# Attention scores: long and short units alternate row by row, on two PSUM pairs and one single bank, with two banks for transposes

## The edit

The rows are no longer taken unit after unit: two units of the order (7 and 0, 6 and 1, 5 and 2, 4 and 3) form a pair, and their rows alternate, one long, one short. The long rows (5 to 8 key tiles) go to the two pairs of banks in turn and each waits for the exponential four rows back; the short rows (1 to 4 key tiles) all go to one single bank and wait for the exponential two rows back. The transposes of queries, keys and probabilities share two banks where they had three. The queries of both units of a pair are now planned for the same nominal time. The number and the shapes of the instructions are the same.

```diff
--- before.py
+++ after.py
@@ -512,11 +512,12 @@
 
 
 
     GROUPS = 2
     TILES = (7, 0, 6, 1, 5, 2, 4, 3)
     SETTLE = 26.0
     V_LAG = 15.0
-    RINGS = 3
+    RINGS = 2
 
     def __init__(self):
         self.units = [(gi, tt) for gi in range(self.GROUPS) for tt in self.TILES]
@@ -527,20 +528,21 @@
         self.first_job = [self.jobs.index((v, 0)) for v in range(self.UNITS)]
         self.last_job = [self.jobs.index((v, tt)) for v, (_, tt) in enumerate(self.units)]
         self.KITEMS = self.GROUPS * 4
+        self.rows = [(2 * w + s, h) for w in range(self.UNITS // 2) for h in range(GROUP) for s in range(2)]
+        self.last_row = [max(n for n, (u, _) in enumerate(self.rows) if u == v) for v in range(self.UNITS)]
 
         row_cost = lambda tt: 2.0 * (1 + tt // CHUNK) + 0.5
         job_cost = 2.0 + 4 * 0.3
         rows_total = sum(GROUP * row_cost(tt) for _, tt in self.units)
         self.period = rows_total + self.JOBS * job_cost
         share = self.period / rows_total
-        starts, at = [], 0.0
-        for _, tt in self.units:
-            starts.append(at)
-            at += GROUP * row_cost(tt) * share
-        starts.append(at)
-        row_at = [starts[n // GROUP] + n % GROUP * row_cost(self.units[n // GROUP][1]) * share for n in range(self.ROWS)]
+        row_at, at = [], 0.0
+        for v, _ in self.rows:
+            row_at.append(at)
+            at += row_cost(self.units[v][1]) * share
+        starts = [row_at[v // 2 * 2 * GROUP] for v in range(self.UNITS)]
         step = self.period / self.JOBS
-        first = max(starts[v + 1] + self.SETTLE - self.first_job[v] * step for v in range(self.UNITS))
+        first = max(row_at[self.last_row[v]] + self.SETTLE - self.first_job[v] * step for v in range(self.UNITS))
         job_at = [first + k * step for k in range(self.JOBS)]
         per_group = self.UNITS // self.GROUPS
         q_at = [starts[v] - 14.0 for v in range(self.UNITS)]
@@ -604,7 +606,7 @@
         GROUPS, UNITS, ROWS, JOBS, KITEMS = plan.GROUPS, plan.UNITS, plan.ROWS, plan.JOBS, plan.KITEMS
         PER_GROUP = UNITS // GROUPS
         NG = B * HKV // GROUPS
-        S_RING, Q_RING, PT, Y_RING = 2, 4, 8, 4
+        Q_RING, PT, Y_RING = 4, 8, 4
         PROBS = JOBS // GROUPS
 
         q_sb, k_sb = staging.q, staging.k
@@ -622,7 +624,8 @@
         y_both = sb("y_both", [P, Y_RING, BANK])
         y_low = sb("y_low", [DH, Y_RING, BANK])
         y_sb = sb("y_sb", [DH, Y_RING, BANK])
-        ps_s = [bank(f"ps_s{i}", 2) for i in range(S_RING)]
+        ps_long = [bank(f"ps_s{i}", 2) for i in range(2)]
+        ps_short = bank("ps_s2")
         ps_t = [bank(f"ps_t{i}") for i in range(plan.RINGS)]
         ps_o = bank("ps_o")
 
@@ -647,10 +650,13 @@
         y_stored = [sem(f"y_stored{i}") for i in range(Y_RING)]
 
         def width(n):
-            return (plan.units[n // GROUP][1] + 1) * P
+            return (plan.units[plan.rows[n][0]][1] + 1) * P
+        def scores_of(n):
+            return ps_long[n // 2 % 2] if n % 2 == 0 else ps_short
 
         def probabilities(of, n):
-            v, h = n // GROUP, n % GROUP
+            v, h = plan.rows[n]
             slot = plan.first_job[v] % PROBS
             return of[:, slot:slot + plan.units[v][1] + 1, h, :]
 
@@ -751,14 +757,14 @@
                         turn.wait(pe, pT_lo_ready, JOBS, k)
 
             def scores(it, n):
-                v, h = n // GROUP, n % GROUP
+                v, h = plan.rows[n]
                 gi, tt = plan.units[v]
                 if h == 0:
                     it.wait(pe, q_ready, UNITS, v)
                     if v % PER_GROUP == 0:
                         it.wait(pe, k_ready, KITEMS, 4 * gi + 3)
-                it.wait(pe, exp_done, ROWS, n - S_RING)
-                out = ps_s[n % S_RING]
+                it.wait(pe, exp_done, ROWS, n - (4 if n % 2 == 0 else 2))
+                out = scores_of(n)
                 banks = 1 + tt // CHUNK
                 for m in range(banks):
                     first = m * BANK
@@ -790,7 +796,7 @@
             def transpose_p(it, k):
                 v, j = plan.jobs[k]
                 if j == 0:
-                    it.wait(pe, p_normed, ROWS, GROUP * v + GROUP - 1)
+                    it.wait(pe, p_normed, ROWS, plan.last_row[v])
                 wait_bank(it, "transpose", k)
                 for h in range(GROUP):
                     last = nc.tensor.transpose(ps_t[plan.bank("transpose", k)][:, h * P:(h + 1) * P].bitcast(F32R),
@@ -828,16 +834,16 @@
         def _(act):
             def copy_queries(it, v):
                 it.wait(act, q_transposed, UNITS, v)
-                it.wait(act, s_done, ROWS, GROUP * (v - Q_RING + 1) - 1)
+                it.wait(act, s_done, ROWS, plan.last_row[v - Q_RING] - (ROWS if v < Q_RING else 0))
                 nc.scalar.activation(qT[:, v % Q_RING].rearrange("p h k -> p (h k)"), ps_t[plan.bank("queries", v)][:], ACT.Copy)\
                     .then_inc(q_ready, 1)
 
             def exponential(it, n):
-                v = n // GROUP
+                v, h = plan.rows[n]
                 it.wait(act, max_ready, ROWS, n)
-                if n % GROUP == 0:
+                if h == 0:
                     it.wait(act, p_transposed, JOBS, plan.last_job[v] - JOBS // GROUPS)
-                nc.scalar.activation(probabilities(prob, n), tiles(ps_s[n % S_RING][:, 0:width(n)], n), ACT.Exp,
+                nc.scalar.activation(probabilities(prob, n), tiles(scores_of(n)[:, 0:width(n)], n), ACT.Exp,
                                      bias=neg_max[:, n:n + 1], accum_out=row_sum[:, n:n + 1]).then_inc(exp_done, 1)
 
             def split_high(it, k):
@@ -866,7 +872,7 @@
         def _(dve):
             def maximum(it, n):
                 it.wait(dve, s_done, ROWS, n)
-                nc.vector.tensor_reduce(neg_max[:, n:n + 1], ps_s[n % S_RING][:, 0:width(n)], axis=AX.X, op=ALU.max,
+                nc.vector.tensor_reduce(neg_max[:, n:n + 1], scores_of(n)[:, 0:width(n)], axis=AX.X, op=ALU.max,
                                         negate=True).then_inc(max_ready, 1)
 
             def reciprocal(it, m):
```

## The computation

```
def _L0_attn_ref(x, Wq, Wk, Wv, Wo):          # x: 4 x 1024 x 1024 f32, H=16, HKV=4, DH=64, GROUP=4
    q = (x @ Wq).reshape(b, t, H, DH);  k, v = ...reshape(b, t, HKV, DH)
    q, k = _apply_rope(q, ...), _apply_rope(k, ...)
    qg = q.reshape(b, t, HKV, GROUP, DH)
    att = jnp.einsum('bthgd,bshd->bhgts', qg, k) / np.float32(np.sqrt(DH))
    att = jnp.where(causal, att, -jnp.inf)
    att = jax.nn.softmax(att, axis=-1)
    y = jnp.einsum('bhgts,bshd->bthgd', att, v).reshape(b, t, d)
    return y @ Wo
...
x = _layernorm(x + _L0_attn_ref(...));  x = _layernorm(x + _L0_xattn_ref(...));  x = _layernorm(x + _L0_ffn_ref(...))
```

## The kernel as it stood

| | |
|---|---|
| median of three executions | 2724.52 us (2723.76 to 2727.03) |
| the profiled execution | 2725.81 us, span 2724.0 us |
| PE busy, whole span | 2506.3 us (92%) |
| DVE, ACT, POOL busy | 1685.8, 1264.5, 897.9 us |
| 900 to 1300 us (inside attention): PE busy | 354.0 us of 400 |
| same stretch: DVE, ACT, POOL busy | 304.5, 316.9, 202.2 us |
| same stretch: granted TensorE clock | 1.00, then 0.98 |

### One profiled run, no edit

One profiled execution on the slowest core, in us unless ns is written; L12 is line 12 of the kernel. 1 busy time (PEld: TensorE's weight loads), 2 busy tenths in 40 slices (PEclk: granted clock), 3 DMA queues, 4 the chain that ended last, 5 costly groups with the idle time before them and its releaser, 6 DMA issues. The chain is left out here.

```text
span 2724.0 us, 42399 instructions
## 1 busy us (share of the span) xinstructions
PE 2506.3 (92%) x13753; PEld 1983.7 (73%) x13769; DVE 1685.8 (62%) x2765; ACT 1264.5 (46%) x2395; POOL 897.9 (33%) x1042
## 2 busy tenths in 40 slices
PE   8999999979899898898889988999989999999797
PEld 6888888857677676676667766888867878787543
DVE  4333333357777777777777776744435655655698
ACT  3111111138888787777878872201023232321298
POOL 1222222225555455555455551211101101010297
PEclk9999999989999999999999998999988999999899
DMA  5333335333333333433333235434321222212255
GB/s 189 124 124 124 123 123 170 109 98 93 88 92 88 87 90 89 100 86 93 90 87 88 71 86 187 180 129 162 123 93 47 88 75 82 81 62 78 101 217 208
DMA packets 218603, 301.16 MB, mean 111 GB/s; under 512 B 78624, under 2 KB 134176, under 8 KB 218400
## 3 DMA queue, kind: packets, MB, share of 16 engines
q1 hardware_dynamic: 218400, 298.63, 35.3%
HBM read 164.37 MB, written 117.44 MB: 103 GB/s over the span
## 5 line engine op out<-in xcount | busy, mean ns | idle before, releaser
L908 POOL TENSOR_SCALAR prob<-prob,factor 128x640 f32<-128x640 f32 (+7 forms) x512 | 376.6, 746 | 516.5 <-DVE factor L874 516.5
L878 DVE TENSOR_TENSOR pT_lo<-ps_t,pT_hi 128x512 fp32r<-128x512 f32 x576 | 397.3, 690 | 172.8 <-ACT pT_hi L846 163.6
L767 PE MATMUL ps_s<-kT,qT 128*128 128x512 f32 (+2 forms) x1536 | 395.5, 366 | 86.1 <-ACT prob L840 84.9
L869 DVE TENSOR_REDUCE neg_max<-ps_s 128x1 f32<-128x640 f32 (+7 forms) x512 | 384.4, 751 | 78.1 <-PE ps_s L769 60.4
L767 PEld LDWEIGHTS ps_s<-kT,qT 128*128 128x128 f32 x1536 | 272.3, 191 | 184.9 <-ACT prob L840 130.3
L846 ACT ACTIVATE pT_hi<-ps_t 128x512 fp32r<-128x512 f32 x576 | 344.0, 597 | 134.2 <-PE ps_t L796 127.8
L840 ACT ACTIVATE prob<-ps_s,neg_max 128x640 f32<-128x640 f32 (+7 forms) x512 | 379.4, 744 | 20.1 <-DVE neg_max L869 19.3
L796 PE MATMUL ps_t<-ident_r,prob_words 128*128 128x128 f32 x2304 | 290.0, 249 | 13.9 <-issue 13.8
L809 PE MATMUL ps_o<-pT_hi,v_sb 128*128 128x512 f32 x576 | 271.5, 471 | 11.7 <-ACT y_both L851 9.4
L796 PEld LDWEIGHTS ps_t<-ident_r,prob_words 128*128 128x128 f32 x2304 | 236.9, 141 | 31.0 <-issue 14.5
L373 ACT ACTIVATE split<-rot 128x1536 fp32r<-128x1536 f32 x32 | 47.6, 1489 | 442.9 <-POOL rot L466 442.9
(11 more groups left out here) (170 smaller groups left out, 4409.7 us busy)
## 6 DMA issues: line engine op xcount, KB each, us to landing
qkv<-split SPq DMA_DIRECT2D x32, 1536.0 KB, 6.3
q_sb<-qkv SPq DMA_DIRECT2D x128, 256.0 KB, 2.7
x_in<-x SPq DMA_DIRECT2D x64, 512.0 KB, 3.3
x_in<-in_x SPq DMA_DIRECT2D x32, 512.0 KB, 6.9
k_sb<-qkv SPq DMA_DIRECT2D x64, 256.0 KB, 4.6
y_low<-y_both SPq DMA_DIRECT2D x128, 128.0 KB, 2.3
yT<-y_sb SPq DMA_DIRECT2D x128, 128.0 KB, 2.6
x_res<-in_x SPq DMA_DIRECT2D x32, 512.0 KB, 3.4
```

Source lines behind the costliest of these rows:

```text
L767: nc.tensor.matmul(out[:, first:first + wide], qT[:, v % Q_RING, h, :], kT[:, gi, part, first:first + wide], start=(part == 0), stop=(part ...
L869: nc.vector.tensor_reduce(neg_max[:, n:n + 1], ps_s[n % S_RING][:, 0:width(n)], axis=AX.X, op=ALU.max, negate=True).then_inc(max_ready, 1)
L878: nc.vector.tensor_tensor(pT_lo[:, k % PT, :], ps_t[plan.bank("transpose", k)][:], pT_hi[:, k % PT, :].bitcast(F32), ALU.subtract).then_in ...
L908: nc.gpsimd.tensor_scalar(row, row, factor[:, n:n + 1], 1.0, ALU.mult, ALU.mult).then_inc(p_normed, 1)
```

## A guess before measuring

The prediction took TensorE, the fullest engine in the attention, and its waits as the bound: 2724.5 - 72 (score waits) + 38 (transpose-bank waits) + 2 (later pipeline fill) = 2693 us, range 2655 to 2738 us.

## Measured

The edit cost 5.2% of the run time.

The changed kernel took 2867.56 us (median of four, 2866.36 to 2871.45) beside 2725.78 us before: a ratio of 1.0522, 95% interval 1.0504 to 1.0540. It is 142 us slower, and the whole of it lies in the attention: the transposes of probabilities run from 592.1 to 1769.3 us, where they ran from 593.1 to 1628.4 us.

What follows compares the result with a forecast made beforehand.

Steps and rivals of the forecast that it cites:

- TensorE's waits set the time in the attention: Attention: TensorE is fullest, busy 354 of 400 us measured; waits removed shorten the time and new waits lengthen it.
- 72 us of the score matmuls' 84.9 us wait for the exponential go: Attention score matmuls: 85% of their 84.9 us wait for the exponential was taken as gone, 72 us.
- What is added is the wait for a transpose bank, and only that: Attention transposes: the wait for a bank was the added wait, 38 us; VectorE and ScalarE keep their work.
- The bank waits cost 38 us: Transposes of queries and keys: 0.4 us for each of 64 query pairs, 0.2 us for each of 64 keys, 38 us.
- they rarely stall: Transposes of probabilities: a bank is held about 2.15 us and two jobs lie about 3 us apart, so stalls are rare.
- The strongest way to a slower kernel: Bank missed at every query and key: 0.75 us at 128 places, about 100 against 85 us; slower by over 0.2%: 0.23.

Runs made afterwards that it cites:

- both faults mended: The changed kernel with jobs planned one step (6.31 nominal) later and ScalarE's output-bank copy planned 2.5 nominal earlier: 2732.39 us, ratio 1.0025.

## Afterwards

### Why the prediction was wrong

The forecast was 2693 us, faster, with a range of 2655 to 2738 us; measured were 2867.56 us.

**The main cause.** The change left too little time between a long unit's last row of scores and the first transposes of its probabilities. In the plan's nominal units, 6.31 of which measured 1.80 us, it did so twice. One reciprocal serves two rows in succession; those two now belong to different units, so the last long row is scaled only after the short row's exponential, and its reciprocal is planned 9.1 units later. And the lag of 26 units, which was counted from the end of the last row's slot, is now counted from its start, which takes another 9.1 units from a long unit. The median time from that reciprocal's end to the first transposes fell from 5.0 to 1.3 us, and TensorE waited 65.0 us for GpSimd's scaling, which before was never waited for.

With one reciprocal for each row the kernel took 2817.39 us, 50 of the 142 us less, and the wait was gone. With the jobs one step (1.80 us) later instead it took 2763.69 us, 104 us less, and the wait was gone too, but this shift also moved the output copy of the second cause to a better place. In both runs the median from reciprocal to transposes was 2.4 us. The same shift in the kernel before, whose lag was 35.1 units already, made it 15 us slower. No run restored the counting from the slot's end by itself.

**The second cause.** In the new order ScalarE's copy of the single output bank stands directly behind an exponential in 14 of a turn's 16 units, 12 times behind that of a long row, of up to 1.1 us; before it was 6 of 16, 2 of them long. The next unit's first multiply waits for the copy: 70.5 us against 9.4 us. With one reciprocal for each row, which leaves the 14 as they are, the wait was 87.2 us. With the jobs one step later (6 of 16, 4 of them long) it was 45.4 us. With the copy planned 2.5 units earlier as well (none) it was 16.5 us, and the kernel took 2732.39 us, 31 us less than with the later jobs alone.

The steps of the prediction, in order:

- *TensorE's waits set the time in the attention.* Right. The waits and busy time of TensorE add up to +148.6 us against 141.6 us between the spans.
- *72 us of the score matmuls' 84.9 us wait for the exponential go, as a short row now has a long one between it and the next user of its bank.* The direction was right and the size wrong: 37.4 us went in the changed kernel and 44 us with both faults mended. Counted row by row, the long rows' 18 us went altogether; the short rows' 67 us fell only to 47.5 us. They have one single bank, and its exponential still ends after the next short row is due.
- *What is added is the wait for a transpose bank, and only that.* This is the step that failed. It put the plan's other distances at nothing without naming them: that from the last row through the shared reciprocal and the scaling to the first transposes, and that from the last multiply of a unit through the copy of the output to the next. Their waits were 0 and 9.4 us in the trace of before, and both depend on the row order that the change replaces. They cost 65.0 and 61.1 us.
- *The bank waits cost 38 us.* About 18 us in the changed kernel, 16.4 us of it for the queries' copies, and 31 us once both faults were mended: not far off, and not what made the loss. Alternating rows with three transpose banks and one score pair less for the long rows took 2871.23 us, and the scaling (50.7 us) and the output copy (79.7 us) were still waited for. That run exchanged one buffer for another and does not price the third bank. In the kernel before, in its own row order, two transpose banks cost 82 us (2809.88 us), with 67.0 us of waits for VectorE's low part at the transposes, where the prediction had said that they rarely stall.
- *The strongest way to a slower kernel: the bank is missed at every query and key, 2740 us.* The side was right and the mechanism was not; that wait stayed small while two others, which the forecast did not name, made the time. Its sum took the whole 85 us of score waits as gone where the forecast took 72 us, and its 2740 us lay outside the stated range.

The Trainium skill, in Perfetto Trace Analysis, section Optimization Strategy, says to look at the gaps of the most contended engine and at the semaphore that each waits for; here that led to the scaling and the output copy. The same section says that a gap repeating on such an engine can mean that buffers in SBUF or PSUM are too few. The trace shows such a gap, 59 times in the stage, but it did not come from want of a transpose bank: with a third one, in exchange for a score buffer, 50.7 us of the 65.0 us stayed, and jobs planned later, with the banks as they were, removed it.

What stays open: with both faults mended the kernel is still 0.25% (0.09% to 0.41%) slower than before, though the scores wait 44 us less. In its trace the waits for the transpose banks (31 us), 7 us more for the output copy and 15 us more of busy time take that up; no run separated these further, nor explains why its executions lie in two groups about 12 us apart. How the lag and the copy's place share the 104 us of the later jobs was not isolated either: the wait for the scaling fell by 65.0 us, that for the copy by 25 us and the busy time by 29 us, while the bank waits grew by 13 us.

### What to carry to other kernels

When the order of work changes in a software pipeline with fixed orders and fixed lags, recompute each lag from the new last producer, from the same point (the end or the start of its slot), and look for instructions that serve two neighbouring items (here one reciprocal for two rows): their neighbours may now belong to different units. A wait that reads zero in the old trace is a statement on the old order, not a free resource; before counting buffers, list each distance in the plan that the reordering moves, and a small copy that frees a single buffer belongs ahead of long work in its engine's order.

### What the runs showed of the hardware

TensorE's clock fell after a short stall. Up to 1111 us the granted clock was 1.00, with TensorE busy 6.64 of 7 us. After the 1.74 us without a matmul (1111.35 to 1113.09 us) the clock granted in 1114 to 1118 us was 0.57, near the lower of its two levels (1.2 GHz), and the weight loads and matmuls of a multiply stretched (0.76 us where 0.46 to 0.48 us is usual for the first of the two). The answer by stretches (busy time and count of each engine, clock, DMA share, GB/s):

```profile
1104.00:1111.00 7.00, 6.64 (x46) 5.11 (x45) 4.80 (x9) 5.72 (x14) 3.63 (x5) 1.00 0.38 107
1111.40:1113.00 1.60, 0.00 (x0) 0.00 (x0) 1.15 (x4) 1.10 (x2) 1.17 (x2) 1.00 0.00 0
1114.00:1118.00 4.00, 4.00 (x19) 3.10 (x17) 2.82 (x5) 2.48 (x7) 0.77 (x2) 0.57 0.00 0
1118.50:1122.00 3.50, 3.06 (x19) 2.46 (x19) 2.43 (x4) 1.80 (x5) 0.75 (x2) 1.00 0.78 228
```

A stall of 1.75 us that ended at 1034.15 was followed by 0.50 in 1036 to 1038 us; one of 1.57 us that ended at 1099.56 was not followed by a fall. In slices of 2 us from 600 us to the end of the stage, the clock was under 0.9 in 34 of 590 slices after and in 11 of 520 before.

Such stretches are part of the 43.5 us of additional busy time: the mean clock of the profiled execution was 0.968 against 0.974 before, which over the spans is 91.7 - 70.8 = 21 us of full-speed time. If the stalls brought the clock down, they cost more than their own length. That was not tried by itself.
